# Scores and values of a graph attention layer: the first four heads scored ahead, the other four inside job 0

### Which function is being tuned?

```python
h = jnp.maximum(_layernorm(x, axis=-1), 0.0)
feat_proj = (feats @ fc_w + fc_b).reshape(bs, n, HEADS, dim).transpose(0, 2, 1, 3)
q = feat_proj @ q_w + q_b
k = feat_proj @ k_w + k_b
logits = q + jnp.swapaxes(k, -1, -2)
masked = logits + (1.0 - adj_mat[:, None]) * NEG
masked = jax.nn.leaky_relu(masked, negative_slope=0.01)
attn = jax.nn.softmax(masked, axis=-1)
out = attn @ feat_proj
out = out.transpose(0, 2, 1, 3).reshape(bs, n, HEADS * dim)
out = out @ fp_w + fp_b + feats
return jax.nn.sigmoid(out)
```

### Which lines change?

Heads are scored in two groups of four. The four heads of group 0 need only the first half of `fc_t`; their score weights for heads 0 and 1 come out of the same products as those heads' value weights (`fp_kq` has the two vectors beside each head's `fp`, put there by GpSimd), so two products of their own fall away. Each tile is multiplied with 8 score weights and 128 value columns of head 0. The score weights of heads 4 to 7 are made after the first scoring, and their scores come out of the products for head 1's values at tile 3 of job 0, all eight tiles at once (before: two tiles ahead of job 0 and six in it). The key maxima, exponentials and query rows of heads 4 to 7 are worked out in jobs 0 to 2, and the query rows are stored in two parts. The load of the late vectors moves behind those of `adj_t`.

```diff
--- before.py
+++ after.py
...
 VEC_COLS = _at
 VEC_FIRST = VEC["fp_b"][0]
-KQ = 2 * H
+KQ = H
...
-        w_all = sb("w_all", [P, KQ + 2 * D])
-        w_kq, w_val = w_all[:, 0:KQ], w_all[:, KQ:].rearrange("p (h d) -> p h d", h=2)
+        w_all = sb("w_all", [P, 2, KQ + D])
+        w_kq, w_val = w_all[:, :, 0:KQ].rearrange("p g (i h) -> p g h i", i=2), w_all[:, :, KQ:]
...
+        kt_ps = [banks[0:GROUP, 0, 2 * P:3 * P], banks[0:GROUP, 6, 0:P]]
+        km_ps = [banks[:, 0, 3 * P:3 * P + GROUP], banks[:, 7, 0:GROUP]]
         kqv_ps = banks[:, 3:6, 0:3 * (KQ + D)].rearrange("p b (k c) -> p b k c", k=3)
...
         def second_slot(t):
-            if t < EARLY_SECOND:
-                return banks[:, 2, (2 + t) * P:(3 + t) * P]
-            return banks[:, 3 + t // (T // 2), t % (T // 2) * P:(t % (T // 2) + 1) * P]
+            return kqv_ps[:, t // 3, t % 3, :]
 
         def o_block(j, i):
...
-            sp.dma_start(fp_cols[:, 0:2 * D], fp_in[:, 0:2 * D]).then_inc(fp_loaded[0], 16)
+            sp.dma_start(fp_kq[:, 2:2 + 2 * D], fp_in[:, 0:2 * D]).then_inc(fp_loaded[0], 16)
             sp.dma_start(half(fc_cols, 1), half(fc_t_in, 1)).then_inc(fc_loaded[1], 16)
-            sp.dma_start(fp_cols[:, 2 * D:], fp_in[:, 2 * D:]).then_inc(fp_loaded[1], 16)
-            sp.dma_start(vecs[:, VEC_FIRST + P:], vecs_in[:, VEC_FIRST:]).then_inc(vecs_loaded[1], 16)
+            sp.dma_start(fp_rest_cols, fp_in[:, 2 * D:]).then_inc(fp_loaded[1], 16)
             for i in range(T // 2):
                 sp.dma_start(adj_t[:, 2 * i:2 * i + 2, :], adj_t_in[:, 2 * i:2 * i + 2, :]).then_inc(adj_loaded[i], 16)
+            sp.dma_start(vecs[:, VEC_FIRST + P:], vecs_in[:, VEC_FIRST:]).then_inc(vecs_loaded[1], 16)
 
 
             sp.wait_ge(r_stored, 16)
             for h in range(1, H):
+                if h == GROUP:
+                    sp.wait_ge(r_stored, 32)
                 if h >= R_ROWS:
...
 
+            pool.wait_ge(vecs_loaded[0], 16)
+            pool.tensor_copy(fp_kq[:, 0:2], vec("kq_w"))
+            pool.tensor_copy(fp_kq[:, 2 + 2 * D:], vec("kq_w")).then_inc(kq_beside_fp, 1)
             pool.wait_ge(consts_ready, 2)
             rstd(0, 0)
             rstd(0, 1)
-            pool.wait_ge(vecs_loaded[0], 16)
...
+                pe.wait_ge(kq_beside_fp, 1)
                 for h in range(2):
-                    last = pe.matmul(block(w_first_ps, h), fc_t[:, h, :], fp[:, h, :], start=True, stop=True)
+                    cols = slice(h * (D + 2), (h + 1) * (D + 2))
+                    last = pe.matmul(w_first_ps[:, cols], fc_t[:, h, :], fp_kq[:, cols], start=True, stop=True)
                 last.then_inc(w_product, 1)
 
...
-            def second_values(*tiles):
-                for t in tiles:
-                    if t == EARLY_SECOND:
-                        pe.wait_ge(values_ready, values_done(0, T - 1))
-                    last = pe.matmul(second_slot(t), block(h0_t, t), w_val[:, 1, :], start=True, stop=True)
-                    if t in (EARLY_SECOND - 1, T - 1):
-                        last.then_inc(z_ready, 1)
+            def second_scores_and_values():
+                pe.wait_ge(values_ready, T)
+                pe.wait_ge(r_turned_read, 1)
+                pe.wait_ge(w_kq_ready, 3)
+                for t in range(T):
+                    last = pe.matmul(second_slot(t), block(h0_t, t), w_all[:, 1, :], start=True, stop=True)
+                last.then_inc(z_ready, 1)
 
             def pair_values(k):
...
+                if k == 1:
+                    pe.wait_ge(q_shift_ready, 2)
+                    pe.wait_ge(k_low_ready, 2)
+                if k == 2:
+                    pe.wait_ge(r_turned_read, 2)
...
-            def score_weights(part):
-                pe.wait_ge(fc_loaded[part], 16)
-                for h in range(part * H // 2, (part + 1) * H // 2):
-                    last = pe.matmul(w_kq_ps[:, h, :], fc_t[:, h, :], kq_w_wide, start=True, stop=True)
-                last.then_inc(kq_product, 1)
+            def score_weights(first, end):
+                pe.wait_ge(fc_loaded[first // GROUP], 16)
+                for h in range(first, end):
+                    slot = w_kq_ps[:, h, :] if h < GROUP else w_kq_late_ps[:, h - GROUP, :]
+                    last = pe.matmul(slot, fc_t[:, h, :], kq_w_wide, start=True, stop=True)
+                if end in (GROUP, H):
+                    last.then_inc(kq_product, 1)
+
+            def turn_key_maxima(g):
+                pe.wait_ge(k_part_ready, g + 1)
+                pe.transpose(kt_ps[g], k_part[:, g * GROUP:(g + 1) * GROUP], ident).then_inc(k_part_turned, 1)
+
+            def spread_key_maxima(g):
+                pe.wait_ge(k_max_ready, g + 1)
+                pe.matmul(km_ps[g], k_max[g][:, :].to_broadcast([GROUP, P]), ident[0:GROUP, 0:GROUP], start=True, stop=True)\
+                  .then_inc(k_max_spread, 1)
 
             pe.wait_ge(ident_ready, 1)
             turn_h0(0)
             turn_h0(1)
             pe.wait_ge(vecs_loaded[0], 16)
-            score_weights(0)
+            score_weights(2, GROUP)
             turn_h0(2)
             first_value_weights()
             turn_h0(3)
-            score_weights(1)
             score_bias()
-            pe.wait_ge(w_kq_ready, 1)
+            pe.wait_ge(w_kq_ready, 2)
             pe.wait_ge(w_val_ready, 1)
             for t in range(T):
                 if t % (T // 2) == 0:
                     pe.wait_ge(h0_t_ready[t // (T // 2)], 1)
                 scores_and_values(t)
-            other_value_weights(2, 5)
-            pe.wait_ge(k_part_ready, 1)
-            pe.transpose(kt_ps, k_part[:, :], ident).then_inc(k_part_turned, 1)
-            other_value_weights(5, 6)
-            pe.wait_ge(k_max_ready, 1)
-            pe.matmul(km_ps, k_max[:, :].to_broadcast([H, P]), ident[0:H, 0:H], start=True, stop=True).then_inc(k_max_spread, 1)
-            other_value_weights(6, H)
-            second_values(*range(EARLY_SECOND))
+            score_weights(GROUP, GROUP + 2)
+            turn_key_maxima(0)
+            score_weights(GROUP + 2, H)
+            spread_key_maxima(0)
+            other_value_weights(2, H)
+            pe.wait_ge(w_kq_ready, 3)
             spread_rows()
 
-            def turn_query_rows():
-                pe.wait_ge(r_col_ready, 2)
-                pe.wait_ge(values_ready, values_done(0, T - 1))
-                pe.matmul(rt_ps, r_col[:, :, :].rearrange("p h t -> p (h t)"), ident, start=True, stop=True)\
-                  .then_inc(r_turned, 1)
+            def turn_query_rows(g):
+                pe.wait_ge(r_col_ready, g + 2)
+                pe.wait_ge(values_ready, (T, 4 * T)[g])
+                pe.matmul(rt_ps[g], r_col[:, g * GROUP:(g + 1) * GROUP, :].rearrange("p h t -> p (h t)"), ident,
+                          start=True, stop=True).then_inc(r_turned, 1)
+
+            def turn_late_key_maxima():
+                pe.wait_ge(values_ready, 3 * T)
+                turn_key_maxima(1)
 
             def output_bias():
                 pe.wait_ge(fp_acc_ready, H + 1)
...
                 if j == 1:
-                    pe.wait_ge(r_turned_read, 1)
+                    pe.wait_ge(k_ready, 2)
                 if j >= 2:
...
-                    attend(j, {2: [turn_query_rows], 3: [lambda: second_values(*range(EARLY_SECOND, T))]})
+                    attend(j, {2: [lambda: turn_query_rows(0)], 3: [second_scores_and_values]})
                     continue
                 if h == 4:
                     pe.wait_ge(b_out_ready, 1)
...
+                attend(j, {3: [turn_late_key_maxima], 5: [lambda: spread_key_maxima(1)]} if h == 1 else
+                       {4: [lambda: turn_query_rows(1)]} if h == 2 else {5: [output_bias]} if h == 3 else {T - 2: [lambda: turn_h1(0)]} if j == len(JOBS) - 1 else {})
 
...
             act.activation(half(h0_t, 0), half(slot_b, 0), ACT.Relu).then_inc(h0_t_ready[0], 1)
+            act.wait_ge(kq_product, 1)
+            copy(w_kq[:, 0, 2:GROUP, :], w_kq_ps[:, 2:GROUP, 0:2]).then_inc(w_kq_ready, 1)
             act.wait_ge(w_product, 1)
-            copy(w_val[:, 0:2, :].rearrange("p h d -> p (h d)"), w_first_ps).then_inc(w_val_ready, 1)
+            copy(w_val[:, :, :], w_first_ps[:, 2:2 + 2 * D].rearrange("p (h d) -> p h d", h=2)).then_inc(w_val_ready, 1)
+            beside = bank_pair(0)[:, 0:4 * (D + 1)].rearrange("p (h c) -> p h c", h=2)[:, :, 0:2]
+            copy(w_kq[:, 0, 0:2, :], beside).then_inc(w_kq_ready, 1)
             act.wait_ge(h0_turned, 2)
             act.activation(half(h0_t, 1), half(slot_b, 1), ACT.Relu).then_inc(h0_t_ready[1], 1)
             act.wait_ge(kq_product, 2)
-            copy(w_kq.rearrange("p (i h) -> p h i", i=2), w_kq_ps[:, :, 0:2]).then_inc(w_kq_ready, 1)
+            copy(w_kq[:, 1, :, :], w_kq_late_ps[:, :, 0:2]).then_inc(w_kq_ready, 1)
 
...
-            act.activation(p_col[:, :, :], k_low[:, :, :], ACT.Exp, scale=HALF_SPAN).then_inc(p_half_ready, 1)
```

(158 more changed lines are left out.)

41 lines of the change are left out of this document (4 added, 37 removed).

### What did one profiled run look like?

The page is one execution under the profiler, slowest core; times in us unless marked ns, Lnnn a source line. Parts: engine busy times, 40 slices in busy tenths (PEclk is TensorE's granted clock), DMA queues, the critical chain, the costliest instruction groups (busy, mean ns, idle before and its releaser), DMA issues.

```text
span 198.9 us, 3856 instructions; the slowest of 8 cores (198.0 to 198.9 us)
## 1 busy us (share of the span) xinstructions
PE 192.5 (97%) x1549; PEld 185.2 (93%) x1549; DVE 170.5 (86%) x335; ACT 70.3 (35%) x161; POOL 12.3 (6%) x23
## 2 busy tenths in 40 slices
PE   7799999999999999999999999999999999999992
PEld 7689999999999999999999999999999999887892
DVE  0927979999999999999999697767789799999584
ACT  2509470400400404240040040003755994963441
POOL 1150000400000000000000041001111000000000
PEclk9999999999999999999999999999999999999999
DMA  5999389220200302102000000000111010000003
GB/s 154 263 325 338 119 218 310 68 109 0 105 3 8 97 3 72 37 0 105 5 0 0 3 0 0 3 0 0 26 23 20 12 18 15 3 0 0 0 0 105
DMA packets 8304, 12.78 MB, mean 64 GB/s; under 512 B 5152, under 2 KB 5984, under 8 KB 7648
## 3 DMA queue, kind: packets, MB, share of 16 engines
q1 hardware_dynamic: 8064, 12.26, 20.4%
q10 hardware_dynamic: 224, 0.30, 0.4%
HBM read 11.47 MB, written 0.56 MB: 60 GB/s over the span
## 4 chain that ended last, share of the span: by engine, by line
PE 90%; DMA 3%; ACT 2%; DVE 1%; SPq 1%; issue 0%
PE banks L576 57%; PE banks L624 9%; PE banks L676 6%; PE banks L694 4%; DMA fc_t<-in_fc_t 3%; PE banks L738 2%; PE banks L665 2%; PE banks L487 1%; PE banks L486 1%; PE banks L485 1%; PE banks L464 1%; ACT values L789 1%; PE banks L601 1%; PE banks L594 1%; PE banks L472 1%; PE banks L501 1%
## 5 line engine op out<-in xcount | busy, mean ns | idle before, releaser
L576 PE MATMUL banks<-values,ring 128*128 128x129 f32 x1024 | 116.6, 275 | 0.1
L576 PEld LDWEIGHTS banks<-values,ring 128*128 128x128 f32 x1024 | 115.4, 192 | 0.5 <-ACT values L789 0.3
L1063 DVE SCALAR_TENSOR_TENSOR ring<-r_row,p_col,adj_t 128x1024 f32<-128x1024 f32 (+2 forms) x72 | 70.9, 1043 | 6.7 <-PE banks L576 5.6
L801 ACT ACTIVATE values<-banks,v_scale 128x128 f32<-128x128 f32 x48 | 13.0, 381 | 31.2 <-PE banks L487 31.2
L1083 DVE SCALAR_TENSOR_TENSOR y<-banks,rden,y 128x128 f32<-128x128 f32 x64 | 17.5, 344 | 0.4
L744 ACT ACTIVATE values<-v_col 128x8 f32<-128x8 f32 x8 | 1.4, 211 | 32.4 <-PE banks L487 32.4
L1184 DVE TENSOR_TENSOR ring<-ring,adj_t 128x1024 f32<-128x1024 f32 x8 | 9.8, 1220 | 0.5 <-ACT ring L928 0.5
L744 ACT ACTIVATE kern_hi_tiles<-ring 128x1024 fp32r<-128x1024 f32 x8 | 8.5, 1058 | 4.3 <-DVE ring L1184 4.2
L1193 DVE TENSOR_TENSOR kern_lo_tiles<-ring,kern_hi_tiles 128x1024 fp32r<-128x1024 f32 x8 | 9.8, 1220 | 0.0
L624 PE MATMUL banks<-conv_hi 128*128 128x256 f32 (+1 forms) x34 | 8.4, 285 | 0.0
L1063 DVE SCALAR_TENSOR_TENSOR ring<-banks,p_col,adj_t 128x1024 f32<-128x1024 f32 x7 | 8.4, 1273 | 0.0
(11 more groups left out here) (221 smaller groups left out, 268.0 us busy)
## 6 DMA issues: line engine op xcount, KB each, us to landing
adj_t<-in_adj_t SPq DMA_DIRECT2D x4, 1024.0 KB, 14.6
r_row<-r_rows SPq DMA_DIRECT2D x7, 512.0 KB, 3.7
layer<-in_raw SPq DMA_DIRECT2D x1, 1472.0 KB, 10.5
fc_t<-in_fc_t SPq DMA_DIRECT2D x2, 256.0 KB, 5.6
out_t<-ring SPq DMA_DIRECT2D x4, 128.0 KB, 1.9
fp<-in_fp SPq DMA_DIRECT2D x1, 384.0 KB, 7.7
late<-in_late SPq DMA_DIRECT2D x1, 368.0 KB, 10.9
ring<-x_blocks SPq DMA_DIRECT2D x16, 20.0 KB, 1.9
```

The costliest lines, as they stand in the source:

```text
L576: last = pe.matmul(o_block(j, i), block(scores, first + i), values[h % 4][:, t, :], start=(t == 0 and i % 3 == 0), stop=(t == T - 1), skip ...
L801: act.activation(values[h % 4][:, t, 0:D], slot_b[:, (2 * i + h % 2) * D:(2 * i + h % 2 + 1) * D], ACT.Copy, scale=v_scale[:, t, h:h + 1]) ...
L1063: dve.scalar_tensor_tensor(out=scores, in0=rows, scalar=p_col[:, t, h:h + 1], in1=edges, op0=ALU.max, op1=ALU.mult).then_inc(tile_filled, 1)
```

### How fast was the old version?

| | before |
|---|---|
| time, median of 3 runs | 200.83 us (200.81 to 203.02) |
| time of the profiled execution | 200.63 us |
| span of the profiled execution, slowest core | 198.9 us (cores 198.0 to 198.9) |
| TensorE busy | 192.5 us (97%) |
| VectorE busy | 170.5 us (86%) |
| ScalarE busy | 70.3 us (35%) |
| GpSimd busy | 12.3 us (6%) |
| attention products, L576 | 116.6 us, 1024 instructions |

### Did it help?

The kernel now needs 0.52% more time.

| | before | after |
|---|---|---|
| time, median of 22 runs each | 200.91 us | 202.13 us |
| ratio of after to before, 95% interval | | 1.0052 (1.0034 to 1.0071) |
| time of the profiled execution | 200.63 us | 202.07 us |
| span of the slowest core | 198.9 us | 200.1 us |
| TensorE busy | 192.5 us | 193.3 us |

The kernel is half a per cent slower, 1.2 us, where 0.2 us had been forecast. The interval excludes 1, so the loss is real though small.

The account below looks back on a forecast made before the run. It took a chain of waits through `fc_t` and scoring to bound the start, and TensorE the jobs. -1.05 + 0.67 + 0.7 - 0.15 = +0.2 us gave 201.0 us, range 200.0 to 201.9 us.

Parts of the forecast that it names:

- better overlap: In the jobs, a saving of about 0.15 us set against the added TensorE work.
- TensorE to be full in the jobs: From the first attention job on, TensorE is busy all 16.00 us, so whatever is put there is paid in full.
- the sign: Over the whole kernel, the change was forecast to come out slightly slower, by +0.2 us.
- the four terms: Start -1.05 us, job 0's wider and added products +0.67, late turning and spreading in jobs 1 and 2 +0.7, overlap -0.15.
- the price of the small products: Jobs 1 and 2: second query-row turning 0.36 us, key maxima turned and spread about 0.35 us, together +0.7 us.
- the gain at the start: Before job 0: 0.9 us until `rstd` binds, plus 0.1 to 0.2 us from handling half the heads, 1.05 us won.
- Head 1's products: Job 0: eight tiles by 144 columns where six by 128 were; 16 instructions take 2.0 us against 1.34, +0.67 us.
- The rival that was named: Job 1: VectorE's 2 us wait isn't absorbed, as much again for head 4's rows; about 205 us, chance 0.02 (over 2% slower).

### Why was the prediction wrong?

The prediction said 201.0 us with 201.9 us as the upper end; 202.13 us were measured against 200.91 us before. It took the change to win 1.05 us at the start and to cost 0.67 us for head 1's wider and additional products and 0.7 us for the small products of heads 4 to 7, less 0.15 us for better overlap: +0.2 us. It rightly held TensorE to be full in the jobs, and the sign came out; but two of the four terms were mis-sized, both to the good side, and the sum was six times too small.

**The main cause** is TensorE's work inside the jobs. TensorE is busy from the first attention product on, so what is put there is paid in full. From the first to the last attention product every core takes 127.5 to 127.6 us where it took 126.0 to 126.1 us: +1.5 us. With the work for the late group of heads left out (their second key maxima and query rows), 1.15 us of it went away; with only its three TensorE products added to the old kernel, nothing else touched, the same 1.09 us came. The rest is head 1's products: two of the eight tiles used to be multiplied ahead of job 0, while ScalarE and VectorE worked out the key exponentials, and cost nothing there. Moving only these two into job 0 of the old kernel cost 0.44 us there, and left TensorE idle for 0.40 us in the place they came from. Together these parts are 0.1 to 0.15 us more than the 1.5 us that the attention grew by: the products between the jobs take 1.41 to 1.42 us where they took 1.42 to 1.45 us, in six places, for a reason that stays open.

**Step that failed: the price of the small products.** The prediction gave the turning and spreading of the late key maxima and the second turning of query rows +0.7 us: 0.36 us by the first turning of query rows in the old kernel, and 0.35 us by the pace of instructions in a full stream. Measured 1.1 to 1.15 us. The transpose was as cheap as thought, 0.11 us. The spreading (two instructions with 4 weight rows and 4 moving columns) and the turning of query rows (two with 32 weight columns and 128 moving ones) took 0.31 and 0.34 us themselves, and the attention products behind each lost another 0.2 us, which was already to be seen in the old kernel, where the 16 attention instructions behind its one turning took 1.98 us in place of 1.79 us and their weight load began after 0.17 us of idle time. Not every product put between attention products has this price: the one for the output bias, two instructions of full size (128 x 128 weights, 131 columns), takes 0.23 us in the changed kernel, the pace of the stream, and nothing is lost behind it. The Trainium skill bears on this: "TensorE: Matmul & The Clock Gate", section "Single matmul latency", gives a single bf16 matmul a constant part beside the time for its columns, in which issue and drain through the array are the largest pieces. The trace agrees only in kind, for fp32 in a stream: 0.51 us for two instructions of 4 columns. Whether the 0.2 us behind is such a drain, no run here shows.

**Step that failed: the gain at the start.** The prediction took -1.05 us from one core's trace, where x landed at 4.5 us and GpSimd had the last part of `rstd` (the layer norm's factor, worked out from x) at 11.66 us. It was right for such a core: two cores of the changed kernel with x at 4.5 and 4.6 us start their attention at 16.4 and 16.6 us, 1.0 to 1.2 us sooner than that core did. But the time is that of the slowest core. Once the second half of `fc_t` is off the path, the start hangs on x, and attention begins 11.9 to 12.0 us after it lands on seven of eight cores; x lands as late as 5.1 us, so the slowest core starts at 17.1 us where it started at 17.6 us. In the old kernel one core whose x landed at 5.0 us already waited for `rstd` and started 11.9 us after x; such a core had nothing to win. The gain was 0.5 us, half of the forecast. With the wait for `rstd` taken away, four cores started 0.7 to 1.0 us sooner after x, while two gained nothing: on them the first products for the values' weights had to wait for the load of `fp`. So even that limit hides another close behind it.

**Head 1's products.** +0.67 us less 0.15 us for overlap was forecast, +0.51 us measured. That the net came out is luck. The prediction reckoned with 144 columns, where the changed kernel multiplies 136 (8 score weights and 128 value columns), and let the time grow with them, 2.0 us for the 16 instructions. They took 1.85 us against 1.34 us for the 12 of before, and of the difference the eight additional columns make 0.06 us. The overlap of 0.15 us cannot be found: 1.85 less 1.34 us is all that job 0 grew by.

**The rival that was named** (VectorE's wait for the late key maxima, taken as 2 us, isn't absorbed and gives 205 us) did not happen. VectorE waited for them for 0.45 to 1.41 us, and TensorE was busy throughout job 1, since VectorE had filled the last score tile of that job at 40.3 us, when TensorE was in the third of eight. With the three products alone on TensorE, and no such wait on VectorE, the attention of the old kernel grew by the same 1.1 us.

The parts add up: -0.46 us at the start, +0.5 us in job 0, +1.0 us in the jobs behind it, +0.1 us after them, +1.15 us of mean span; the times differ by 1.2 us.

### What carries over to other kernels?

Work in a stretch where an engine waits for others was free here; moved into a stretch where that engine is full it cost all of its time. So before taking something off a start chain, count what leaves a gap and what enters a full stretch, on that engine. Price a small product between full ones by what one like it costs in the trace, with the delay behind it, and not by its columns: here 0.11 us for a one-instruction transpose, but half a microsecond for the spreading and for the turning of query rows.

When the limit of a start is removed, read the next limit on all cores, not on the one that was the slowest under the old limit: where the new one is a load, the core that gets its data last sets the time.

### What did the runs show of the hardware?

A product of two instructions with 4 rows and 4 columns, put between full ones, cost 0.51 us in all, and one with 32 weight columns and 128 moving ones 0.53 us, both in the changed kernel and with these products added alone to the old one. A transpose of one instruction of 4 weight columns between the same neighbours cost 0.11 us, the price of one attention instruction, and left nothing behind. A product of two instructions of full size (128 x 128 weights, 131 columns) cost 0.23 us and left nothing behind either. The granted clock was 0.995 or more on every core of these executions.

The same load of the first half of x at the head of the queue landed between 3.9 and 5.1 us on the eight cores of one execution of the changed kernel, and not on the same cores each time: core 6 was early in the changed kernel (3.9 us) and middling in the old one (4.5 us). This spread of 1.2 us is as large as the gain that was sought.
